# One kernel, two masked attentions: low halves all on VectorE, some row work on ScalarE, GpSimd left with three small operations a chunk

## The chip, the cores and the metric

The kernel runs on one core of a Trainium2 chip. The metric is the device time of one execution in microseconds (us), the median of three runs. Profiles come from single executions of the same program.

## The reference

x has 4096 rows of 128 columns, adj is a 4096 x 4096 matrix of zeros and ones. Four layers follow one another, each added to x:

```
x = x + gnn0(layernorm(x), adj)   # attention A: softmax of masked cosine scores, mean with the own row
x = x + ffn0(layernorm(x))        # 30 steps of tanh, silu, layernorm, 128x128 product
x = x + gnn1(layernorm(x), adj)   # attention B: softmax(q k^T / sqrt(128), masked) v, then elu
x = x + ffn1(layernorm(x))        # gelu(x W1 + b1), one of 8 experts per row: p_e (H Wd[e] + bd[e])
```

A masked softmax row without a neighbour gets the mean of all values (B) or the row itself (A). The change touches the two attentions, and the rounding of the experts' weights, which is done during attention A.

## The kernel before

The function `attention` is run for A and for B. Each attention has 8 chunks of 512 query rows, each chunk 16 steps of 256 keys; a step's tile is 128x1024 (two blocks of 128 keys by 512 queries). A "quad" is four steps; f counts quads through all chunks, st is the step in the quad. Everything that must be precise is split into two float16 halves, high and low, and multiplied by TensorE (PE) in three products.

One step in order: PE computes the scores with six matmuls into one of two PSUM tiles (`scores`, L465 to L467). ScalarE (ACT) takes the exponential into prob (`exps`, L531). VectorE (DVE) multiplies by adj > 0 (`mask`, L611). ACT rounds prob to float16 (`highs`, L538). The low half, prob - hi, is made by DVE for the first three steps of a quad (`lows`, L619) and by GpSimd (POOL) for the fourth (L567). PE multiplies both halves with the values, six matmuls, accumulating in p_o (`values`, L478 to L480).

The order on each engine is written out. PE runs the scores of a step, then the values of the step three before it (LAG). ACT runs the exponential of a step, then the high half of the step before; DVE the mask of a step, then the low half of the step before. Prob, hi and lo are rings of four tiles. SP loads adj, two steps a transfer, four transfers ahead.

When a chunk is done, its end is spread over the next chunk's steps. At step 3 DVE copies the sums from PSUM (`leave`, L626); after step 5 PE turns them into rows (`to_rows`, L490) in PSUM tile p_r; from step 6 on DVE runs one part of `finish` at each step, after that step's mask and low half. In A: small 128x4 operations at steps 6 to 9 (L639 to L651), scaling of x by row factors at step 10 (L658, four 128x128 tiles), division and sum at step 11 (L664, four tiles), statistics of the new rows at step 12 (L167, two). In B: two small ones at 6 and 7, division at step 8 (L686, four tiles), rows without neighbours at 9 (L691, four tiles), elu at 10 to 14 (L696, an exponential by ACT L542, L699, L702), statistics at 15. POOL inverts the statistics at the chunk's end (`invert_rows`, three 128x4 operations, L176 to L181), behind its fourth low half. The last chunk's end has nothing beside it.

In A POOL also scales, rounds and subtracts an eighth of the experts' weights per chunk, six operations on 128x512 and 128x64 tiles (`split_weights`, L579 to L590).

Of the kernel before, what the change touches and what calls it, by code (L numbers as in the profile page):

```python
# [392 lines left out]
def attention(k, tag, adj, adj_in):  # L393
# [8 lines left out]
    LAG = 3  # L402
    POOL_STEP = 3
    QUADS = STEPS // 4
    LEAVE, TO_ROWS, FINISH = 3, 5, 6
    adj_dram = k.io["adj_t"]
    with ExitStack() as ctx:
# [8 lines left out]
        p_r = k.ps(tag + "p_r", [P, 2, 512], ctx)  # L416
        names = ("s_ready", "exp_ready", "masked", "hi_ready", "lo_ready", "lo_pool_ready", "o_ready", "gathered_ready",
                 "r_ready", "post", "row_part", "x_done", "split" if is_a else "elu_exp")
# [7 lines left out]
        def wait_split(eng, f, st):  # L426

            if st == POOL_STEP:
                eng.wait_ge(s["lo_pool_ready"], f + 1)
            else:  # L430
                eng.wait_ge(s["lo_ready"], 3 * f + st + 1)

# [6 lines left out]
        r_row = [p_r[:, t // 2, 129 * (t % 2):129 * (t % 2) + D] for t in range(TPC)]  # L439
        den = p_r[:, :, 0:258].rearrange("p b (t e) -> p b t e", e=129)[:, :, :, D]  # L440

        @block.sync
# [13 lines left out]
        def _(pe):  # L456
# [27 lines left out]
            def to_rows(c):  # L484

                pe.wait_ge(s["gathered_ready"], c + 1)
                if exists(c - 1):
                    pe.wait_ge(s["post"], c)
# [37 lines left out]
        def _(act):  # L526
# [8 lines left out]
            def highs(f, st):  # L535
                act.wait_ge(s["masked"], 4 * f + st + 1)
                wait_used(act, f, st)
                nc.scalar.copy(hi[st][:], prob[st][:]).then_inc(s["hi_ready"], 1)  # L538

            def elu(c):  # L540
# [3 lines left out]
            def chunk(c, first):  # L544

                for q in range(QUADS):
                    f = QUADS * c + q
                    for st in range(4):
                        exps(f, st)
                        if st > 0:  # L550
                            highs(f, st - 1)
                        elif exists(f - 1):
                            highs(f - 1, 3)
                        if not is_a and not first and 4 * q + st == FINISH + 5:
                            elu(c - 1)

            peeled(act, CHUNKS, chunk)
            highs(QUADS * CHUNKS - 1, 3)
            if not is_a:
                elu(CHUNKS - 1)  # L560

        @block.gpsimd
        def _(pool):
            def lows(f):
                pool.wait_ge(s["hi_ready"], 4 * f + POOL_STEP + 1)
                wait_used(pool, f, POOL_STEP)
                nc.gpsimd.tensor_tensor(lo[POOL_STEP][:], prob[POOL_STEP][:], hi[POOL_STEP][:],  # L567
                                        ALU.subtract).then_inc(s["lo_pool_ready"], 1)

            def split_weights(c, part):  # L570

                def eighths(tensors, width):
                    return [t[:, ds(width // CHUNKS * c, width // CHUNKS)] for t in tensors]

                flat = [w[:].rearrange("p c e d -> p (c e d)") for w in (k.wd, k.wd_hi, k.wd_lo)]
                wd, wd_hi, wd_lo = eighths(flat, HC * E * D)
                w1, w1_hi, w1_lo = eighths((k.w1, k.w1_hi, k.w1_lo), HID)
                if part == 0:
                    nc.gpsimd.tensor_tensor(wd, wd, k.e_scale[:, 1:2].broadcast_to([P, HC * E * D // CHUNKS]),  # L579
                                            ALU.mult).then_inc(s["split"], 1)  # L580
                    nc.gpsimd.tensor_tensor(w1, w1, k.e_scale[:, 3:4].broadcast_to([P, HID // CHUNKS]),
                                            ALU.mult).then_inc(s["split"], 1)
                elif part == 1:
                    pool.wait_ge(s["split"], 4 * c + 2)
                    nc.gpsimd.tensor_copy(wd_hi, wd).then_inc(s["split"], 1)
                    nc.gpsimd.tensor_copy(w1_hi, w1).then_inc(s["split"], 1)
                elif part == 2:
                    pool.wait_ge(s["split"], 4 * c + 4)
                    nc.gpsimd.tensor_tensor(wd_lo, wd, wd_hi, ALU.subtract)
                    nc.gpsimd.tensor_tensor(w1_lo, w1, w1_hi, ALU.subtract)  # L590

            def chunk(c, first):
                for q in range(QUADS):
                    lows(QUADS * c + q)
                    if is_a:
                        split_weights(c, q)
                if not first:
# [6 lines left out]
        def _(dve):  # L604
# [16 lines left out]
            def leave(c, par):  # L621

                dve.wait_ge(s["o_ready"], STEPS * (c + 1))
                if exists(c - 1):
                    dve.wait_ge(s["r_ready"], c)
                nc.vector.tensor_copy(gathered[:], p_o[par][:]).then_inc(s["gathered_ready"], 1)  # L626

# [3 lines left out]
            def finish_a(c, part):  # L631
# [16 lines left out]
                elif part == 3:  # L648
# [5 lines left out]
                                                   ALU.mult, ALU.mult).then_inc(s["row_part"], 1)  # L654
                elif part == 4:
                    dve.wait_ge(s["row_part"], 7 * c + 7)
                    for t in range(TPC):
                        last = nc.vector.tensor_scalar(rows[:, 0, t, :], tile(c, t), x_factor[:, t:t + 1],  # L658
                                                       offset[:, t:t + 1], ALU.mult, ALU.add)
                    last.then_inc(s["x_done"], 1)  # L660
                elif part == 5:
                    dve.wait_ge(s["x_done"], c + 1)
                    for t in range(TPC):
# [3 lines left out]
                elif part == 6:  # L667
                    dve.wait_ge(s["post"], c + 1)
                    measure_rows(k, x_stats, c)

            def finish_b(c, part):
# [8 lines left out]
                elif part == 1:  # L680
                    dve.wait_ge(s["x_done"], 5 * c + 1)
                    nc.vector.reciprocal(inv_den, some_den).then_inc(s["x_done"], 1)
                elif part == 2:
                    dve.wait_ge(s["x_done"], 5 * c + 2)
                    for t in range(TPC):
                        last = nc.vector.tensor_scalar(total[:, t, :], r_row[t], inv_den[:, t:t + 1], None, ALU.mult)  # L686
                    last.then_inc(s["post"], 1)
                elif part == 3:
                    dve.wait_ge(s["post"], c + 1)
                    for t in range(TPC):  # L690
# [3 lines left out]
                elif part == 4:  # L694
                    dve.wait_ge(s["x_done"], 5 * c + 3)
                    nc.vector.tensor_scalar(negative, att, 0.0, None, ALU.min).then_inc(s["row_part"], 1)  # L696
# [3 lines left out]
                elif part == 8:  # L700
                    dve.wait_ge(s["x_done"], 5 * c + 4)
                    nc.vector.scalar_tensor_tensor(x, total, -1.0, x, ALU.add, ALU.add).then_inc(s["x_done"], 1)  # L702
                elif part == 9:
                    dve.wait_ge(s["x_done"], 5 * c + 5)
                    measure_rows(k, x_stats, c)
# [3 lines left out]
            def chunk(c, par):  # L709
                for q in range(QUADS):  # L710
                    for st in range(4):
# [3 lines left out]
                        elif exists(QUADS * c + q - 1):  # L715
                            lows(QUADS * c + q - 1, 3)
                        if exists(c - 1):
                            if 4 * q + st == LEAVE:
                                leave(c - 1, 1 - par)
                            if 4 * q + st >= FINISH:  # L720
                                finish(c - 1, 4 * q + st - FINISH)

# [5 lines left out]
            lows(QUADS * CHUNKS - 1, 3)  # L728
            leave(CHUNKS - 1, 1)
            for part in range(STEPS - FINISH):  # L730
# [1252 lines left out]
```

## Time and profile before

| | us |
|---|---|
| median of three runs | 1438.46 (1437.83 to 1439.5) |
| the profiled execution's time | 1437.77 |
| its span, first to last instruction | 1435.9 |
| DVE busy of the span | 1258.8 (88%) |
| PE busy | 1301.5 (91%) |
| ACT busy | 1093.5 (76%) |
| POOL busy | 738.1 (51%) |

Attention A lies at about 76 to 441 us of the span, attention B at 900 to 1263 us; the 30 steps of ffn0 lie between them, the experts behind. A row of the timeline gives start, duration, engine, line, operation, what it writes and reads, shapes and count, and in brackets the idle time before it and what ended that. "Busy" of two instructions that overlap in the engine's pipeline is counted once.

### The profile page before, as it was taken

What the parts mean: (1) busy time and instruction counts of PE and PEld (TensorE: products, weight loads), DVE (VectorE), ACT (ScalarE), POOL (GpSimd) and SP (SyncE); (2) the same over time, 40 slices, a digit from 0 to 9 for tenths busy, and PEclk for the clock granted to TensorE, in tenths of its full rate; (3) what the DMA queues carried; (4) which work ended last, traced back from release to release, by engine and by line L of the source; (5) the groups of instructions that cost most, each with busy time, mean ns of one, the idle gap of its engine ahead of it and who ended that gap; (6) DMA issues with size and microseconds to landing.
All of it is one profiled execution on the core that took longest, in us unless ns stands there. A gap on an engine that the chain in (4) does not pass through costs nothing. (4 is left out here: it accounts for less than half of the span.)

```text
span 1435.9 us, 27702 instructions
## 1 busy us (share of the span) xinstructions
PE 1301.5 (91%) x7722; PEld 809.9 (56%) x7782; DVE 1258.8 (88%) x2260; ACT 1093.5 (76%) x1741; POOL 738.1 (51%) x780
## 2 busy tenths in 40 slices
PE   5589999999995999999999996999999999878695
PEld 4434444444442888899999983344444444334474
DVE  5779999999997999999999998789999999876363
ACT  5567777776763999999999985777888777664573
POOL 3234555455543888888888882123323334226154
PEclk9789999999997999999999998999999999988898
DMA  7035555555526993000000002455555555102330
GB/s 261 1 136 190 202 177 188 191 204 179 193 96 191 335 335 94 0 0 0 0 0 0 0 0 118 150 202 184 197 190 190 204 182 197 58 23 98 97 94 22
DMA packets 64679, 185.93 MB, mean 129 GB/s; under 512 B 4190, under 2 KB 46434, under 8 KB 48116
## 3 DMA queue, kind: packets, MB, share of 16 engines
q1 hardware_dynamic: 61236, 178.40, 36.3%
q0 software_dynamic: 2816, 6.37, 1.3%
q10 hardware_dynamic: 576, 0.53, 0.1%
q8 instruction: 26, 0.43, 0.1%
q14 instruction: 25, 0.20, 0.0%
HBM read 144.71 MB, written 41.09 MB: 129 GB/s over the span
## 5 line engine op out<-in xcount | busy, mean ns | idle before, releaser
L932 PE MATMUL r_p_y<-w_ffn,r_z_t 128*128 128x128 f32 x1920 | 253.1, 275 | 5.1 <-DVE x_rows L1041 1.7
L932 PEld LDWEIGHTS r_p_y<-w_ffn,r_z_t 128*128 128x128 f32 x1920 | 253.1, 192 | 6.9
L567 POOL TENSOR_TENSOR b_lo<-b_prob,b_hi 128x1024 f16<-128x1024 f32 x32 | 79.9, 2498 | 268.9 <-ACT b_hi L538 268.9
L611 DVE SCALAR_TENSOR_TENSOR b_prob<-b_adj,b_prob 128x1024 f32<-128x1024 int32 x128 | 188.2, 1474 | 24.4 <-ACT b_prob L531 24.1
L1004 DVE BATCH_NORM_STATS2 r_parts<-r_z 128x6 f32<-128x256 f32 x480 | 205.8, 520 | 1.3 <-ACT r_z L956 1.3
L1054 POOL TENSOR_TENSOR r_stat<-r_stat,r_minus_half 128x8 f32<-128x8 f32 x120 | 196.3, 1636 | 9.4
L611 DVE SCALAR_TENSOR_TENSOR a_prob<-a_adj,a_prob 128x1024 f32<-128x1024 int32 x128 | 182.2, 1424 | 19.9 <-ACT a_prob L531 19.9
L531 ACT ACTIVATE b_prob<-b_p_s,shift,g_unit 128x1024 f32<-128x1024 f32 x128 | 154.0, 1203 | 52.1 <-PE b_p_s L467 51.8
L997 DVE SCALAR_TENSOR_TENSOR r_h<-r_tanh,r_p_y 128x512 f32<-128x512 f32 x240 | 186.8, 778 | 1.6 <-ACT r_tanh L952 1.5
L531 ACT ACTIVATE a_prob<-a_p_s 128x1024 f32<-128x1024 f32 x128 | 131.0, 1023 | 73.5 <-PE a_p_s L467 73.5
L567 POOL TENSOR_TENSOR a_lo<-a_prob,a_hi 128x1024 f16<-128x1024 f32 x32 | 81.6, 2549 | 181.5 <-ACT a_hi L538 181.5
L952 ACT ACTIVATE r_tanh<-r_p_y 128x512 f32<-128x512 f32 x240 | 144.5, 602 | 17.8 <-PE r_p_y L910 17.8
L538 ACT CAST a_hi<-a_prob 128x1024 f16<-128x1024 f32 x128 | 133.0, 1039 | 27.6 <-DVE a_prob L611 26.2
L956 ACT ACTIVATE r_z<-r_h 128x512 f32<-128x512 f32 x240 | 151.2, 630 | 3.4 <-DVE r_h L997 3.4
L921 PE MATMUL r_p_t<-early,r_z_unit 128*128 128x128 f32 x960 | 149.0, 278 | 0.0
L960 ACT COPY r_z_t<-r_p_t 128x512 f32<-128x512 f32 x240 | 140.3, 584 | 6.5 <-PE r_p_t L921 6.5
L538 ACT CAST b_hi<-b_prob 128x1024 f16<-128x1024 f32 x128 | 132.6, 1036 | 14.6 <-DVE b_prob L611 14.0
L1012 DVE TENSOR_TENSOR r_z_unit<-r_z,r_stat 128x384 f32<-128x384 f32 x240 | 137.8, 575 | 2.2 <-POOL r_stat L1054 2.2
L619 DVE TENSOR_TENSOR a_lo<-a_prob,a_hi 128x1024 f16<-128x1024 f32 x96 | 128.2, 1336 | 0.0
L619 DVE TENSOR_TENSOR b_lo<-b_prob,b_hi 128x1024 f16<-128x1024 f32 x96 | 116.6, 1215 | 0.8
L478 PE MATMUL a_p_o<-a_hi,row_hi 128*128 128x512 f16 x256 | 97.3, 380 | 15.0 <-DVE a_lo L619 14.3
L921 PEld LDWEIGHTS r_p_t<-early,r_z_unit 128*128 128x128 f32 x960 | 105.0, 141 | 9.1 <-issue 1.3
(307 smaller groups left out, 2925.5 us busy)
## 6 DMA issues: line engine op xcount, KB each, us to landing
a_adj<-in_adj_t SPq DMA_DIRECT2D x64, 1024.0 KB, 4.8
b_adj<-in_adj_t SPq DMA_DIRECT2D x64, 1024.0 KB, 4.8
sorted_rows<-blank SPq DMA_DIRECT2D x7, 4160.0 KB, 32.7
e_got<-sorted_rows SPq DMA_DIRECT2D x36, 130.0 KB
sorted_rows<-blank SPq DMA_DIRECT2D x1, 4290.0 KB, 34.5
x_rows<-in_x SPq DMA_DIRECT2D x4, 512.0 KB, 7.4
wd_raw<-in_wd SPq DMA_DIRECT2D x1, 2048.0 KB
late<-in_late SPq DMA_DIRECT2D x1, 756.0 KB
```

The lines of the kernel that those rows point to most:

```text
L531: nc.scalar.activation(prob[st][:], p_s[st % 2][:], ACT.Exp, bias=0.0 if is_a else k.shift[:, 0:1], scale=1.0 / UNIT ** 2 if is_a else k.g ...
L538: nc.scalar.copy(hi[st][:], prob[st][:]).then_inc(s["hi_ready"], 1)
L567: nc.gpsimd.tensor_tensor(lo[POOL_STEP][:], prob[POOL_STEP][:], hi[POOL_STEP][:], ALU.subtract).then_inc(s["lo_pool_ready"], 1)
L611: nc.vector.scalar_tensor_tensor(prob[st][:], adj[transfer % ADJ][:, st % 2, :], 0.0, prob[st][:], ALU.is_gt, ALU.mult).then_inc(s["masked ...
L619: nc.vector.tensor_tensor(lo[st][:], prob[st][:], hi[st][:], ALU.subtract).then_inc(s["lo_ready"], 1)
L921: last = nc.tensor.transpose(p_t[g % TB][:, P * t:P * t + P], z_unit[g][:, D * t:D * t + D], k.ident[:])
L932: last = nc.tensor.matmul(out[:, D * t:D * t + D], z_t[g % R][:, P * t:P * t + P], k.w_ffn[:], start=False, stop=(t == TPC - 1), skip_grou ...
L952: nc.scalar.activation(tanh[g % R][:], p_y[g % YB][:], ACT.Tanh).then_inc(s["tanh_ready"], 1)
L956: nc.scalar.activation(z[g][:], h[g % R][:], ACT.Silu).then_inc(s["z_ready"], 1)
L997: nc.vector.scalar_tensor_tensor(h[g % R][:], tanh[g % R][:], 0.01, p_y[g % YB][:], ALU.mult, ALU.add)\
L1004: last = nc.vector.bn_stats(parts[g // 2][:, TPC // 2 * (g % 2) + i, :], tiles(z[g])[:, 2 * i:2 * i + 2, :].rearrange("p t d -> p d t"))
L1054: nc.gpsimd.tensor_tensor(stat[m][:, 1, :], stat[m][:, 0, :], minus_half[:], ALU.pow)\
```

## The change

The low halves of all four steps of a quad go to DVE; POOL's `lows` is gone, and with it a semaphore of its own. `leave` goes from DVE to ACT, at the same step 3. In A the scaling of x goes from DVE (step 10) to ACT (step 10, behind that step's exponential and high half); DVE's division and sum is spread over steps 11 and 12, two tiles each, the statistics come at step 13. In B the division goes from DVE (step 8) to ACT (step 8); the rows without neighbours are spread over steps 9 and 10, and the rest comes one step later (elu's exponential at step 12), the statistics at 15 as before. The weights are no longer scaled in place: ACT writes the high half with the scale (step 13 of each chunk of A, 128x512 and 128x64), DVE the low half in one operation each (step 15). POOL keeps `invert_rows` alone. ACT's loop now has two chunks in its body, as those of PE and DVE had.

```diff
         def wait_split(eng, f, st):
-            if st == POOL_STEP:
-                eng.wait_ge(s["lo_pool_ready"], f + 1)
-            else:
-                eng.wait_ge(s["lo_ready"], 3 * f + st + 1)
+            eng.wait_ge(s["lo_ready"], 4 * f + st + 1)
...
+            def leave(c, par):
+                act.wait_ge(s["o_ready"], STEPS * (c + 1))
...
+                nc.scalar.copy(gathered[:], p_o[par][:]).then_inc(s["gathered_ready"], 1)
+            def scale_x(c):
+                act.wait_ge(s["row_part"], 7 * c + 7)
...
+                for t in range(TPC):
+                    last = nc.scalar.activation(rows[:, 0, t, :], k.x[:, ds(TPC * c + t, 1), :], ACT.Identity,
+                                                bias=small[:, 5, t:t + 1], scale=small[:, 4, t:t + 1])
+            def divide(c):
+                act.wait_ge(s["x_done"], 6 * c + 2)
+                for t in range(TPC):
+                    last = nc.scalar.activation(rows[:, 3, t, :], r_row[t], ACT.Copy, scale=small[:, 1, t:t + 1])
...
+            def weights_high(c):
+                (wd, wd_hi, _), (w1, w1_hi, _) = eighths(c)
+                nc.scalar.activation(wd_hi, wd, ACT.Copy, scale=k.e_scale[:, 1:2])
+                nc.scalar.activation(w1_hi, w1, ACT.Copy, scale=k.e_scale[:, 3:4]).then_inc(s["split"], 1)
...
+                        now = 4 * q + st
+                        if exists(c - 1):
+                            if now == LEAVE:
+                                leave(c - 1, 1 - par)
+                            if is_a and now == FINISH + 4:
+                                scale_x(c - 1)
+                            if not is_a and now == FINISH + 2:
+                                divide(c - 1)
+                            if not is_a and now == FINISH + 6:
+                                elu(c - 1)
+                        if is_a and now == STEPS - 3:
+                            weights_high(c)
...
         def _(pool):
-            def lows(f):
...
-            def split_weights(c, part):
...
             def chunk(c, first):
-                for q in range(QUADS):
-                    lows(QUADS * c + q)
-                    if is_a:
-                        split_weights(c, q)
                 if not first:
                     invert_rows(k, x_stats, pool, c - 1)
...
             def lows(f, st):
-                if st == POOL_STEP:
-                    return
...
+            def weights_low(c):
+                (wd, wd_hi, wd_lo), (w1, w1_hi, w1_lo) = eighths(c)
+                dve.wait_ge(s["split"], c + 1)
+                nc.vector.scalar_tensor_tensor(wd_lo, wd, k.e_scale[:, 1:2], wd_hi, ALU.mult, ALU.subtract)
+                nc.vector.scalar_tensor_tensor(w1_lo, w1, k.e_scale[:, 3:4], w1_hi, ALU.mult, ALU.subtract)
```

## Rows read from the trace of the kernel before

**Rows 1.** Busy by engine in windows, one chunk of A, one of B, to_rows to to_rows

```profile
core 0: us, PE busy (x) PEld busy (x) DVE busy (x) ACT busy (x) POOL busy (x), PEclk, DMA share, GB/s
178.14:222.42 44.28, 42.67 (x201) 19.52 (x200) 42.47 (x46) 31.59 (x34) 23.42 (x14) 1.00 0.53 189
...
999.91:1043.62 43.71, 42.94 (x201) 19.33 (x200) 41.99 (x44) 34.98 (x34) 14.39 (x8) 1.00 0.55 193
```

**Rows 2.** Timeline of PE, both attentions

```profile
116.92 0.38 PE L478 MATMUL a_p_o<-a_hi,row_hi 128*128 128x512 f16 x1 [0.36 <-DVE a_lo L619]
...
222.42 1.05 PE L490 MATMUL a_p_r<-late,a_gathered 128*128 128x129 f32 x8
223.31 0.38 PE L465 MATMUL a_p_s<-mov_hi,sta_hi 128*128 x1
...
243.32 0.39 PE L478 MATMUL a_p_o<-a_hi,row_hi 128*128 128x512 f16 x1 [0.40 <-DVE a_lo L619]
...
249.86 0.38 PE L478 MATMUL a_p_o<-a_hi,row_hi 128*128 128x512 f16 x1 [1.19 <-DVE a_lo L619]
...
908.39 0.39 PE L478 MATMUL b_p_o<-b_hi,row_hi 128*128 128x512 f16 x1 [0.93 <-DVE b_lo L619]
...
956.32 1.05 PE L490 MATMUL b_p_r<-wv_aug,b_gathered 128*128 128x129 f32 x8
```

**Rows 3.** Timeline of DVE in a chunk of A

```profile
212.10 2.11 DVE L611 SCALAR_TENSOR_TENSOR a_prob<-a_adj,a_prob 128x1024 f32<-128x1024 int32 x1 [0.96 <-ACT a_prob L531]
...
215.27 1.21 DVE L611 SCALAR_TENSOR_TENSOR a_prob<-a_adj,a_prob 128x1024 f32<-128x1024 int32 x1
216.41 1.21 DVE L619 TENSOR_TENSOR a_lo<-a_prob,a_hi 128x1024 f16<-128x1024 f32 x1
...
229.03 0.15 DVE L640 TENSOR_SCALAR a_small<-a_p_r 128x4 f32<-128x4 f32 x1
...
232.64 2.08 DVE L647 TENSOR_TENSOR a_small<-a_small,rstd 128x4 f32<-128x4 f32 x1
...
241.94 1.21 DVE L619 TENSOR_TENSOR a_lo<-a_prob,a_hi 128x1024 f16<-128x1024 f32 x1
243.08 1.11 DVE L664 SCALAR_TENSOR_TENSOR x_rows<-a_p_r,a_small,a_rows 128x128 f32 x4
...
246.31 0.75 DVE L167 BATCH_NORM_STATS2 x_stats<-x_rows  x2
```

**Rows 4.** Timeline of POOL in A

```profile
210.50 2.63 POOL L567 TENSOR_TENSOR a_lo<-a_prob,a_hi 128x1024 f16<-128x1024 f32 x1 [6.12 <-ACT a_hi L538]
...
215.59 1.76 POOL L181 TENSOR_TENSOR rstd<-a_variance,minus_half 128x4 f32 x1 [0.19 <-POOL a_variance L179]
...
431.40 2.12 POOL L567 TENSOR_TENSOR a_lo<-a_prob,a_hi 128x1024 f16<-128x1024 f32 x1 [5.64 <-ACT a_hi L538]
```

**Rows 5.** Groups by line, DVE, 140 to 400 us (a_) and 960 to 1240 us (b_)

```profile
L611 DVE SCALAR_TENSOR_TENSOR a_prob<-a_adj,a_prob 128x1024 f32<-128x1024 int32 x95 | 135.1, 1422 | 10.8 <-ACT a_prob L531 10.8
L619 DVE TENSOR_TENSOR a_lo<-a_prob,a_hi 128x1024 f16<-128x1024 f32 x71 | 93.5, 1316 | 0.0
...
L611 DVE SCALAR_TENSOR_TENSOR b_prob<-b_adj,b_prob 128x1024 f32<-128x1024 int32 x103 | 153.4, 1494 | 10.6 <-ACT b_prob L531 10.6
...
L699 DVE SCALAR_TENSOR_TENSOR b_rows<-b_rows 128x512 f32<-128x512 f32 x6 | 4.1, 678 | 0.0
L696 DVE TENSOR_SCALAR b_rows<-b_rows 128x512 f32<-128x512 f32 x7 | 2.9, 417 | 0.0
```

**Rows 6.** Timeline of ACT, in A and in ffn0

```profile
224.89 1.02 ACT L531 ACTIVATE a_prob<-a_p_s 128x1024 f32<-128x1024 f32 x1 [1.52 <-PE a_p_s L467]
...
600.83 0.39 ACT L967 ACTIVATE r_z_unit<-r_z,r_stat 128x128 f32<-128x128 f32 x1
601.12 0.57 ACT L960 COPY r_z_t<-r_p_t 128x512 f32<-128x512 f32 x1
```

**Rows 7.** Groups by line, whole span: exponentials of B, low halves of the experts

```profile
L531 ACT ACTIVATE b_prob<-b_p_s,shift,g_unit 128x1024 f32<-128x1024 f32 x128 | 154.0, 1203 | 52.1 <-PE b_p_s L467 51.8
...
L1822 DVE SCALAR_TENSOR_TENSOR e_hid_lo<-e_hid,e_scale,e_hid_hi 128x512 f16<-128x512 f32 x40 | 29.8, 750 | 24.0 <-ACT e_hid_hi L1789 23.5 <-issue 0.5
```

More of the change, by code:

```diff
@@ L402, in attention @@
     LAG = 3
-    POOL_STEP = 3
     QUADS = STEPS // 4
@@ L416, in attention @@
         p_r = k.ps(tag + "p_r", [P, 2, 512], ctx)
-        names = ("s_ready", "exp_ready", "masked", "hi_ready", "lo_ready", "lo_pool_ready", "o_ready", "gathered_ready",
+        names = ("s_ready", "exp_ready", "masked", "hi_ready", "lo_ready", "o_ready", "gathered_ready",
                  "r_ready", "post", "row_part", "x_done", "split" if is_a else "elu_exp")
@@ L440, in attention, with eighths @@
         den = p_r[:, :, 0:258].rearrange("p b (t e) -> p b t e", e=129)[:, :, :, D]
+        def eighths(c):
+            flat = [w[:].rearrange("p c e d -> p (c e d)") for w in (k.wd, k.wd_hi, k.wd_lo)]
+            return [[t[:, ds(width // CHUNKS * c, width // CHUNKS)] for t in tensors]
+                    for tensors, width in ((flat, HC * E * D), ((k.w1, k.w1_hi, k.w1_lo), HID))]
         @block.sync
@@ L487, in to_rows @@
                 if exists(c - 1):
-                    pe.wait_ge(s["post"], c)
+                    pe.wait_ge(s["post"], 2 * c if is_a else c)
                 for t in range(TPC):
@@ L538, in highs @@
                 nc.scalar.copy(hi[st][:], prob[st][:]).then_inc(s["hi_ready"], 1)
+            def leave(c, par):
+                act.wait_ge(s["o_ready"], STEPS * (c + 1))
+                if exists(c - 1):
+                    act.wait_ge(s["r_ready"], c)
+                nc.scalar.copy(gathered[:], p_o[par][:]).then_inc(s["gathered_ready"], 1)
+            def scale_x(c):
+                act.wait_ge(s["row_part"], 7 * c + 7)
+                if exists(c - 1):
+                    act.wait_ge(s["post"], 2 * c)
+                for t in range(TPC):
+                    last = nc.scalar.activation(rows[:, 0, t, :], k.x[:, ds(TPC * c + t, 1), :], ACT.Identity,
+                                                bias=small[:, 5, t:t + 1], scale=small[:, 4, t:t + 1])
+                last.then_inc(s["x_done"], 1)
+            def divide(c):
+                act.wait_ge(s["x_done"], 6 * c + 2)
+                for t in range(TPC):
+                    last = nc.scalar.activation(rows[:, 3, t, :], r_row[t], ACT.Copy, scale=small[:, 1, t:t + 1])
+                last.then_inc(s["post"], 1)
             def elu(c):
@@ L542, in elu, with chunk @@
                 nc.scalar.activation(rows[:, 2], rows[:, 1], ACT.Exp).then_inc(s["elu_exp"], 1)
-            def chunk(c, first):
+            def weights_high(c):
+                (wd, wd_hi, _), (w1, w1_hi, _) = eighths(c)
+                nc.scalar.activation(wd_hi, wd, ACT.Copy, scale=k.e_scale[:, 1:2])
+                nc.scalar.activation(w1_hi, w1, ACT.Copy, scale=k.e_scale[:, 3:4]).then_inc(s["split"], 1)
+            def chunk(c, par):
                 for q in range(QUADS):
@@ L553, in chunk @@
                             highs(f - 1, 3)
-                        if not is_a and not first and 4 * q + st == FINISH + 5:
-                            elu(c - 1)
-            peeled(act, CHUNKS, chunk)
-            highs(QUADS * CHUNKS - 1, 3)
-            if not is_a:
+                        now = 4 * q + st
+                        if exists(c - 1):
+                            if now == LEAVE:
[8 more added lines that the diff above has]
+                            weights_high(c)
+            chunk(0, 0)
+            chunk(1, 1)
+            with act.Fori(1, CHUNKS // 2) as cc:
+                chunk(2 * cc, 0)
+                chunk(2 * cc + 1, 1)
+            highs(QUADS * CHUNKS - 1, 3)
+            leave(CHUNKS - 1, 1)
+            if is_a:
+                scale_x(CHUNKS - 1)
+            else:
+                divide(CHUNKS - 1)
                 elu(CHUNKS - 1)
@@ L563, in _ @@
         def _(pool):
-            def lows(f):
[L565 to L568, printed above, removed]
-            def split_weights(c, part):
[L572 to L590, printed above, removed]
             def chunk(c, first):
-                for q in range(QUADS):
-                    lows(QUADS * c + q)
-                    if is_a:
-                        split_weights(c, q)
                 if not first:
@@ L619, in lows @@
                 nc.vector.tensor_tensor(lo[st][:], prob[st][:], hi[st][:], ALU.subtract).then_inc(s["lo_ready"], 1)
[L621 to L626, printed above, removed]
+            def weights_low(c):
[3 more added lines that the diff above has]
+                nc.vector.scalar_tensor_tensor(w1_lo, w1, k.e_scale[:, 3:4], w1_hi, ALU.mult, ALU.subtract)
             def tile(c, t):
@@ L654, in finish_a @@
                                                    ALU.mult, ALU.mult).then_inc(s["row_part"], 1)
[L655 to L661, printed above, removed]
+                elif part in (5, 6):
                     dve.wait_ge(s["x_done"], c + 1)
-                    for t in range(TPC):
+                    for t in range(2 * part - 10, 2 * part - 8):
                         last = nc.vector.scalar_tensor_tensor(tile(c, t), r_row[t], inv_den[:, t:t + 1],
@@ L666, in finish_a @@
                     last.then_inc(s["post"], 1)
-                elif part == 6:
-                    dve.wait_ge(s["post"], c + 1)
+                elif part == 7:
+                    dve.wait_ge(s["post"], 2 * c + 2)
                     measure_rows(k, x_stats, c)
@@ L680, in finish_b @@
                 elif part == 1:
-                    dve.wait_ge(s["x_done"], 5 * c + 1)
+                    dve.wait_ge(s["x_done"], 6 * c + 1)
                     nc.vector.reciprocal(inv_den, some_den).then_inc(s["x_done"], 1)
[L683 to L688, printed above, removed]
+                elif part in (3, 4):
                     dve.wait_ge(s["post"], c + 1)
-                    for t in range(TPC):
+                    for t in range(2 * part - 6, 2 * part - 4):
                         last = nc.vector.scalar_tensor_tensor(att[:, t, :], k.v_mean[:], k.empty[:, ds(TPC * c + t, 1)],
@@ L693, in finish_b @@
                     last.then_inc(s["x_done"], 1)
-                elif part == 4:
-                    dve.wait_ge(s["x_done"], 5 * c + 3)
+                elif part == 5:
+                    dve.wait_ge(s["x_done"], 6 * c + 4)
                     nc.vector.tensor_scalar(negative, att, 0.0, None, ALU.min).then_inc(s["row_part"], 1)
@@ L700, in finish_b @@
                 elif part == 8:
-                    dve.wait_ge(s["x_done"], 5 * c + 4)
+                    dve.wait_ge(s["x_done"], 6 * c + 5)
                     nc.vector.scalar_tensor_tensor(x, total, -1.0, x, ALU.add, ALU.add).then_inc(s["x_done"], 1)
                 elif part == 9:
-                    dve.wait_ge(s["x_done"], 5 * c + 5)
+                    dve.wait_ge(s["x_done"], 6 * c + 6)
                     measure_rows(k, x_stats, c)
@@ L716, in chunk @@
                             lows(QUADS * c + q - 1, 3)
[L717 to L721, printed above, removed]
+                        if exists(c - 1) and 4 * q + st >= FINISH:
+                            finish(c - 1, 4 * q + st - FINISH)
+                        if is_a and 4 * q + st == STEPS - 1:
+                            weights_low(c)
             chunk(0, 0)
@@ L728, in _ @@
             lows(QUADS * CHUNKS - 1, 3)
-            leave(CHUNKS - 1, 1)
             for part in range(STEPS - FINISH):
```

## The prediction

> **What bounds the kernel now.** I first looked at how busy each engine is in one chunk of either attention [rows 1]. A chunk of A takes 44.28 us; TensorE (PE) is busy 42.67 of them and VectorE (DVE) 42.47, ScalarE (ACT) 31.59, GpSimd (POOL) 23.42. In B it is 43.71 us with 42.94, 41.99, 34.98 and 14.39. So PE leads, DVE runs beside it almost without a gap, ACT has room, and the TensorE clock is granted in full (1.00, the 2.4 GHz level).
>
> Next, what a chunk would cost PE if it never waited, from PE's timeline [rows 2]. In the first chunk of B nothing of an earlier chunk is left to finish, and PE goes from the first values product (908.39, half way through step 3) to to_rows (956.32, after step 5 of the next chunk): 18.5 steps in 47.93 us, 2.59 us a step. Sixteen steps are 41.45, to_rows adds 0.89 (222.42 to 223.31): 42.34 us. So PE loses 1.94 us in a chunk of A and 1.37 in one of B. The same timeline shows where: values products start late at 243.32 and 249.86, idle 0.40 and 1.19, both released by DVE's low half; each start slips about 0.16 more, because a matmul lasts 0.38 but the next normally starts 0.216 after it. That makes 1.91 of the 1.94.
>
> Then, why DVE is late [rows 3, 4]. A mask alone takes 1.21; the one at 212.10 takes 2.11, and it lies under POOL's low half (210.50 to 213.13). At 232.64 a 128x4 operation takes 2.08 where its like take 0.15 (229.03). By groups [rows 5], masks average 1.42 in A and 1.49 in B, A's low halves 1.32. Back to back, 1024-wide operations start every 1.14 (215.27 to 216.41; 241.94 to 243.08). POOL's work thus costs DVE nearly what it takes from it.
>
> **The change part by part.** The bound stays PE's 42.34 a chunk, plus what it waits; so I count by how much DVE's low halves come late.
>
> *The margin.* Scores that begin at 223.31 give an exponential at 224.89 [rows 2, 6], 1.58 later. Values of that step start 3.5 steps later, at 9.07; PE starts 0.17 behind the end of the low half (241.94 + 1.21, then 243.32), so that must end by 8.90. Undelayed: the next step's exponential at 4.17, 1.02 long, its mask 1.14, then the low half 1.21: 7.54. The margin is 1.36 in A, 1.17 in B, where an exponential takes 1.20 [rows 7].
>
> *Low halves of the fourth step on DVE.* Four per chunk, 1.14 each: 4.6 us more. A DVE step is now always mask and low half, 2.28 against PE's 2.59: 0.31 of lateness is regained each step. POOL's long operations go, and with them the excess on masks, 16 x 0.21 in A and 16 x 0.28 in B (3.4 and 4.5), A's low halves (12 x 0.11 = 1.3) and the blocked 128x4 operation (1.9). DVE's work per chunk of A becomes 32 x 1.14 + small ones 0.6 + divisions 1.04 + statistics 0.68 + weights 0.76 = 39.6, under PE's 42.34.
>
> *leave on ACT.* 0.57 for a 128x512 copy out of PSUM [rows 6]. ACT's spare time per step is 2.59 - 31.59/16 = 0.62 in A, and 2.59 - (34.98 - 0.6 for elu)/16 = 0.44 in B. It lies two steps before to_rows and hides; without cover it would be 0.1 in B. DVE is relieved of one such copy.
>
> *Four tiles scaled or divided on ACT.* No row has Identity with two row operands or a row tile out of PSUM. Nearest is L967, 128x128 with one row factor: 0.39 long, the next starts after 0.29 [rows 6]. From below 0.15 a tile (a mere 128x4 operation), from above 0.57 (a 128x512 copy). I take 0.29, as the shape is the same: 1.17 for four. Queued behind them on ACT is the next exponential, late by 1.17 - 0.62 = 0.55 in A, 1.17 - 0.44 = 0.73 in B; for it wait a mask and the low half behind it. The scores two steps on don't notice. The semaphore that ACT waits for comes from small DVE operations of the step before, which end ahead of ACT's high half; I price that wait at 0, and at 0.2 if DVE is late there.
>
> *A's account.* Lateness at step 11 is 0.55. Each of steps 11 and 12 adds two tiles, 0.52, less 0.31: 0.76, 0.97. Statistics (0.75 long, next start 0.07 earlier: 0.68) make 1.34 at step 14; step 14 regains to 1.03. The weights' low half is a 128x512 operation like L1822, 0.75 [rows 7], with a 128x64 one about 0.76 by starts: 1.48 at step 16. Over the margin by 0.12, call it 0.13 of stall; then nothing is added until step 11 of the next chunk. The weights' high half on ACT at step 13 (about 0.8, bounds 0.57 and 1.5) makes an exponential 0.2 late, at worst 0.9, less than DVE already is. Saved per chunk: 1.94 - 0.13 = 1.81, in seven chunks 12.7 us.
>
> *B's account.* 0.73 at step 9; two steps of two tiles: 0.94, 1.15; the minimum (0.42 long, 0.35 by starts) 1.19 at step 12; 0.88; then two 128x512 operations (0.68 long, 0.61) 1.18 and 1.48; statistics 1.85 at step 16. Stall 1.85 - 1.17 = 0.68. Elu's exponential waits at ACT about as long as before. Saved: 0.69, in seven chunks 4.8 us.
>
> *First chunk and ends.* In A's first chunk POOL's work makes PE wait too; the larger wait (116.92) is 0.36 + 0.16, saved 0.5. When the last scores are done nothing hides the last low half: POOL needs 2.12 (431.40, [rows 4]), DVE 1.21, but on DVE weights or statistics stand ahead of it; half of 0.91, 0.45 in each attention: 0.9. Behind the last chunk, ACT's four tiles take 1.26 with a hop, DVE's 1.11 before: 0.2 lost over both. The first chunk of B and everything outside the attentions stay, and no engine there waits for anything moved.
>
> *Sum.* 12.7 + 4.8 + 0.5 + 0.9 - 0.2 = 18.7 us. The profiled execution took 1437.77 (span 1435.9): 1419.1. The median of before lies 0.69 above the profiled one: 1419.8.
>
> **The rivals.**
>
> *ACT's tiles are dearer.* With lateness x after them, stall is x + 0.93 - 1.36 in A and x + 1.12 - 1.17 in B. At 0.39 a tile (no overlap) x is 0.94 and 1.12, stalls 0.51 and 1.07: savings 10.0 + 2.1 + 1.2, time 1425.2. At 0.57 x is 1.66 and 1.85, stalls 1.23 and 1.80: 5.0 - 3.0 + 0.9, time 1435.6. For it: no such row. Against: L967's 0.29. At 0.15 x is 0 and 0.16, stalls 0 and 0.11: 13.6 + 8.8 + 1.4, time 1414.7.
>
> *DVE's long operations aren't POOL's doing.* If masks keep 1.42 and 1.49 and A's low halves 1.32 (with adj's transfers, say, as cause), a chunk of A holds 16 x (1.42 + 1.32 - 0.14) + 3.1 = 44.7 us of DVE, one of B 16 x (1.49 + 1.21 - 0.14) + 3.5 = 44.5: DVE is the bound, 0.4 and 0.8 over today's, slower by 8.4, time 1446.9. It decides where mask and low half together need over 2.57 us in A, 2.51 in B. For it: DVE gets 4.6 us more per chunk. Against: every operation of rows 3 that starts clear of POOL's large ones takes 1.21.
>
> *POOL's small operations hold DVE up.* invert_rows now runs right behind the statistics, when DVE is latest. If its longest, 1.76 (215.59, [rows 4]), shut DVE out, lateness is 1.34 + 1.76 at A's step 14 and 3.24 at 16, 3.61 in B: stalls 1.88 and 2.44, savings 0.4 - 7.5 + 1.2, time 1444.4. Against: mask and low half at 215.27 and 216.41 lie beside that very operation and start 1.14 apart [rows 3]. The Trainium skill (SBUF — State Buffer, the section on SBUF's two separate sides) says that a VectorE operation with two SBUF inputs and a GpSimd operation share a pair of ports under an exclusive lock: whichever starts first keeps it for its whole instruction, the other blocks fully. By that rule a small operation that gets there first would hold DVE as in this rival; the trace agrees with the lock for POOL's large operations (2.11 at 212.10), but shows the small one as the one that waits.
>
> **How the numbers follow.** Likeliest, the account: 0.58, own range 1414 to 1424. Dearer tiles, 1424 to 1436: 0.26, of which 0.04 end within 0.2% (2.9 us, about what a measurement of this kernel can tell from no change). DVE's operations long anyway: 0.06. POOL's small ones in the way: 0.04. Still faster than 1414, no stall left at all: 0.06. The range 1414 to 1435 leaves out the last three and little more. Faster 0.86, same 0.04, slower 0.10.
>
> **What would show it.** Chunks of A from to_rows to to_rows near 42.5 us, of B near 43.0. Masks and low halves at 1.21 throughout. POOL under 5 us a chunk. One late values product at each chunk's end, none elsewhere. Four tiles on ACT starting 0.29 apart, no gap at `scale_x` before its first tile. It is wrong if the 128x1024 operations of DVE stay above 1.3, if an exponential starts over 1 us late behind ACT's tiles, or if PE waits for scores' tiles instead of low halves.

## The result, and the profile after

The changed kernel takes 1416.07 us (median of 4 runs, 1413.44 to 1417.24) against 1438.14 (4 runs) before: ratio 0.9844, interval 0.9827 to 0.9862, or 22.1 us less. Forecast were 1419.8, between 1414 and 1435, on the faster side at 0.86. The profiled execution of after, 1413.44 (span 1411.6), is the lowest of its four and 24.3 under the profiled one of before. Split by stretches of the span (the recurrence is the 30 steps of ffn0), these 24.3 are:

```
stretch of the span                                    before     after    difference
start to A's first scores                               76.44     73.87     -2.57
A, first scores to the recurrence's first DVE work     366.88    353.56    -13.32
recurrence and the normalisation ahead of B            457.21    456.30     -0.91
B, first scores to the experts                         363.25    356.19     -7.06
experts and end                                        172.12    171.68     -0.44
```

The code ahead of A's first scores is the same in both, and over nine profiled runs of this study they start anywhere between 72.75 and 76.55; those 2.57 us are not the change's. The attentions give 20.4, where 18.7 was forecast. First, one chunk of each by engine, over the stretches that [rows 1] show of before (the same columns: length, busy time of each engine, PE's clock, DMA):

```profile
171.94:214.53 42.59, 42.54 (x201) 19.59 (x200) 40.03 (x48) 34.21 (x40) 18.95 (x6) 1.00 0.54 198
983.17:1025.68 42.51, 42.50 (x201) 19.69 (x200) 40.20 (x43) 36.09 (x39) 11.72 (x4) 1.00 0.55 198
```

A chunk of A has gone from 44.28 to 42.59, one of B from 43.71 to 42.51, against the floor of 42.34 that the prediction read off PE. DVE does four low halves more and is still busy 2.4 and 1.8 less. Its groups, as in [rows 5] (behind the bar: busy us, mean ns, then the idle time before):

```profile
L634 DVE TENSOR_TENSOR a_lo<-a_prob,a_hi 128x1024 f16<-128x1024 f32 x99 | 121.0, 1222 | 0.0
L628 DVE SCALAR_TENSOR_TENSOR a_prob<-a_adj,a_prob 128x1024 f32<-128x1024 int32 x98 | 120.0, 1224 | 15.6 <-ACT a_prob L533 14.1
...
L628 DVE SCALAR_TENSOR_TENSOR b_prob<-b_adj,b_prob 128x1024 f32<-128x1024 int32 x91 | 111.3, 1223 | 12.9 <-ACT b_prob L533 12.9
L634 DVE TENSOR_TENSOR b_lo<-b_prob,b_hi 128x1024 f16<-128x1024 f32 x91 | 111.2, 1222 | 0.0
```

Masks that averaged 1422 and 1494 ns now take 1224 and 1223. On PE, one values product a chunk is still clearly late, by too little for the profile to show as idle; A's and B's:

```profile
205.46 0.39 PE L480 MATMUL a_p_o<-a_hi,row_hi 128*128 128x512 f16 x1
...
1016.61 0.39 PE L480 MATMUL b_p_o<-b_hi,row_hi 128*128 128x512 f16 x1
```

The matmul ahead of 205.46 starts at 205.03, so this start is 0.43 later where 0.216 is the rule, 0.21 lost; at 1016.61 it is 0.17. Another in A loses 0.03, at 200.06. Reckoned the same way, the two late products of [rows 2] lost 0.56 and 1.35. A chunk of B before, not shown there, lost 1.34 at four values products. These are the two largest, 0.52 and 0.53:

```profile
1023.55 0.39 PE L478 MATMUL b_p_o<-b_hi,row_hi 128*128 128x512 f16 x1 [0.36 <-POOL b_lo L567]
...
1037.14 0.39 PE L478 MATMUL b_p_o<-b_hi,row_hi 128*128 128x512 f16 x1 [0.37 <-DVE b_lo L619]
```

The first waited for GpSimd's own low half: in B part of the loss was GpSimd being late itself, not VectorE being held up by it.

ACT's timeline has the moved tiles (start, length, instruction, idle time before):

```profile
227.28 1.02 ACT L533 ACTIVATE a_prob<-a_p_s 128x1024 f32<-128x1024 f32 x1 [0.63 <-PE a_p_s L469]
...
229.14 1.65 ACT L555 ACTIVATE a_rows<-x_rows,a_small 128x128 f32 x4
230.69 1.00 ACT L533 ACTIVATE a_prob<-a_p_s 128x1024 f32<-128x1024 f32 x1
...
421.64 1.65 ACT L555 ACTIVATE a_rows<-x_rows,a_small 128x128 f32<-128x128 f32 x4 [2.26 <-DVE a_small L665]
...
1033.25 1.20 ACT L533 ACTIVATE b_prob<-b_p_s,shift,g_unit 128x1024 f32<-128x1024 f32 x1 [0.45 <-PE b_p_s L469]
...
1035.29 1.14 ACT L563 ACTIVATE b_rows<-b_p_r,b_small 128x128 f32<-128x128 f32 x4
1036.30 1.23 ACT L533 ACTIVATE b_prob<-b_p_s,shift,g_unit 128x1024 f32<-128x1024 f32 x1
```

A's four occupy ACT for 1.55 us (229.14 to 230.69), B's for 1.01: 0.39 and 0.25 a tile, where 0.29 was taken for both.

### The profile page after: what moved, and what is told of

The parts are those of the page before. It is cut to its first block and busy times, and to the rows that moved or that the text cites. A ratio compares the mean times of both kernels' runs of the same rounds, so it can differ in the third digit from the quotient of the medians.

```text
span 1411.6 us, 27642 instructions
## 1 busy us (share of the span) xinstructions
PE 1297.1 (92%) x7782; PEld 811.1 (57%) x7782; DVE 1231.0 (87%) x2260; ACT 1124.5 (80%) x1837; POOL 626.7 (44%) x668
## 5 line engine op out<-in xcount | busy, mean ns | idle before, releaser
L1005 DVE BATCH_NORM_STATS2 r_parts<-r_z 128x6 f32<-128x256 f32 x480 | 199.0, 492 | 1.0 <-ACT r_z L957 1.0
L176 POOL TENSOR_TENSOR b_variance<-x_stats,inv_d 128x4 f32<-128x4 f32 x8 | 54.7, 6836 | 302.6 <-DVE x_stats L167 302.6
L998 DVE SCALAR_TENSOR_TENSOR r_h<-r_tanh,r_p_y 128x512 f32<-128x512 f32 x240 | 180.2, 751 | 1.8 <-ACT r_tanh L953 1.8
L628 DVE SCALAR_TENSOR_TENSOR b_prob<-b_adj,b_prob 128x1024 f32<-128x1024 int32 x128 | 156.6, 1223 | 26.9 <-ACT b_prob L533 26.8
L628 DVE SCALAR_TENSOR_TENSOR a_prob<-a_adj,a_prob 128x1024 f32<-128x1024 int32 x128 | 156.7, 1224 | 24.9 <-ACT a_prob L533 23.0
L634 DVE TENSOR_TENSOR a_lo<-a_prob,a_hi 128x1024 f16<-128x1024 f32 x128 | 156.4, 1222 | 0.0
L634 DVE TENSOR_TENSOR b_lo<-b_prob,b_hi 128x1024 f16<-128x1024 f32 x128 | 156.3, 1221 | 0.0
L176 POOL TENSOR_TENSOR a_variance<-x_stats,inv_d 128x4 f32<-128x4 f32 x8 | 34.2, 4272 | 252.4 <-DVE x_stats L167 156.7
L1013 DVE TENSOR_TENSOR r_z_unit<-r_z,r_stat 128x384 f32<-128x384 f32 x240 | 131.0, 547 | 2.2 <-POOL r_stat L1055 2.2
```

The source lines that it names most:

```text
L628: nc.vector.scalar_tensor_tensor(prob[st][:], adj[transfer % ADJ][:, st % 2, :], 0.0, prob[st][:], ALU.is_gt, ALU.mult).then_inc(s["masked ...
L998: nc.vector.scalar_tensor_tensor(h[g % R][:], tanh[g % R][:], 0.01, p_y[g % YB][:], ALU.mult, ALU.add)\
L1005: last = nc.vector.bn_stats(parts[g // 2][:, TPC // 2 * (g % 2) + i, :], tiles(z[g])[:, 2 * i:2 * i + 2, :].rearrange("p t d -> p d t"))
```

## The experiments

Each was timed beside fresh runs of the kernel before, and its ratio and difference are against these: 1435.83 (11 runs) for the first four, 1436.21 (9 runs) for the last three.

**The fourth low half on DVE, alone.** Before, with `lows` on DVE for all four steps; GpSimd keeps the rounding of the weights, at the same place in the chunk.

```diff
-            if st == POOL_STEP:
-                eng.wait_ge(s["lo_pool_ready"], f + 1)
-            else:
-                eng.wait_ge(s["lo_ready"], 3 * f + st + 1)
+            eng.wait_ge(s["lo_ready"], 4 * f + st + 1)
...
-                nc.gpsimd.tensor_tensor(lo[POOL_STEP][:], prob[POOL_STEP][:], hi[POOL_STEP][:],
-                                        ALU.subtract).then_inc(s["lo_pool_ready"], 1)
```

> Of the change only this: the fourth step's low half goes from GpSimd to VectorE; weights stay on GpSimd (at the same places of the chunk), row work stays on VectorE. My theory (GpSimd's long operations hold VectorE's masks and low halves up, and late low halves make TensorE wait): in A the weights' six operations still do that, VectorE has 16 x 2.28 + 0.6 + 2.1 + 0.7 + 0.6 = 40.5 us a chunk plus 3 to 4 us of holding, so a chunk of A stays at 43.4 to 44.5 us; a chunk of B falls to 42.8 to 43.1. Time 6 to 12 us below before. Rival one (the late low half is GpSimd's own slowness, 2.1 to 2.8 us against 1.21): A falls as far as in the whole change but for VectorE's row work, to 42.7 or less; time 14 to 18 us below before. Rival two (the gain is the row work taken off VectorE): no gain, both chunks as before or longer, since VectorE gets more to do.

Measured: 1422.54 us, ratio 0.9911 (0.9895 to 0.9928). The same two chunks by windows:

```profile
173.55:217.06 43.51, 42.66 (x202) 19.59 (x200) 42.76 (x51) 31.56 (x33) 12.60 (x10) 1.00 0.55 194
988.91:1031.77 42.86, 42.68 (x201) 19.50 (x200) 41.65 (x49) 34.89 (x34) 14.61 (x4) 1.00 0.55 196
```

Both chunks lie in the ranges; the time is 13.3 under before, a little more than expected. In B this edit is worth 0.86 of the 1.20 a chunk; in A only 0.78 of 1.69. So in A a low half late by GpSimd's own slowness is not the cause, which would have brought the chunk to 42.7; in B it has its part, since the wait of 0.52 for GpSimd's low half is in the 0.86.

**The weights' rounding off GpSimd, alone.** Before, with `split_weights` replaced by `weights_high` on ACT and `weights_low` on DVE as in the change; GpSimd keeps its low half.

```diff
-                    if is_a:
-                        split_weights(c, q)
...
+                        if is_a and 4 * q + st == STEPS - 3:
+                            weights_high(c)
...
+                        if is_a and 4 * q + st == STEPS - 1:
+                            weights_low(c)
```

> Of the change only this: the experts' weights go from GpSimd to ScalarE (high halves) and VectorE (low halves); GpSimd keeps the fourth step's low half, row work stays on VectorE. My theory: in A the long stalls by the weights' operations go (a 128x4 operation at 2.08 us, masks beside them), but one long GpSimd operation per quad stays: a chunk of A at 43.0 to 43.6 us; B unchanged at 43.71. Time 4 to 9 us below before. Rival one (GpSimd's own slowness in the fourth low half): A stays at 44 or above, no gain. Rival two (row work): no gain, A longer by up to 0.8 us as VectorE has the weights' low half on top.

Measured: 1432.71 us, ratio 0.9975 (0.9965 to 0.9986), 3.1 less. A chunk of A averages 43.92, so it gains 0.4; both are less than expected. B stays. DVE's groups in A say why:

```profile
L621 DVE SCALAR_TENSOR_TENSOR w_lo<-late,e_scale,w_hi (+1 forms) x6 | 12.9, 2151 | 0.0
L642 DVE TENSOR_TENSOR a_small<-a_small,rstd 128x4 f32<-128x4 f32 x6 | 12.6, 2092 | 0.0
```

The 128x4 operation, which takes 0.15 when free [rows 3], is held 2.09 as before. The expectation put that hold down to the weights. But in the kernel before, too, GpSimd was making a low half while it lasted (232.64 to 234.72):

```profile
232.11 2.59 POOL L567 TENSOR_TENSOR a_lo<-a_prob,a_hi 128x1024 f16<-128x1024 f32 x1 [5.29 <-ACT a_hi L538]
```

And the smaller of the weights' own low halves (128x64, 0.29 in the changed kernel), now on DVE, is held as well, 2.15. One long operation a quad that stays on GpSimd still finds something on DVE to hold.

**Both, without the row work on ACT.** The two edits above together: all that the change takes from GpSimd, with the gather copy, the scaling and the division left on DVE.

> Both moves off GpSimd together, but the row work (copy of the sums, scaling, division) stays on VectorE at its old steps. My theory: lateness of low halves adds up to 1.8 us in either attention, margins are 1.4 and 1.2: stalls of about 0.4 and 0.6, so 42.7 us a chunk of A and 42.9 of B; time 14 to 18 us below before, that is most of the change's 22. Rival two (row work taken off VectorE is the gain): less than 8 us below before.

Measured: 1418.62 us, ratio 0.9877 (0.9861 to 0.9894), 17.2 less, some 0.78 of the change's 22.1.

```profile
173.13:215.79 42.66, 42.52 (x202) 19.59 (x201) 41.47 (x53) 32.51 (x35) 14.68 (x4) 1.00 0.56 196
985.16:1028.01 42.85, 42.67 (x202) 19.50 (x200) 41.64 (x49) 34.89 (x34) 14.60 (x4) 1.00 0.56 196
```

As expected. In A the single edits gain 0.78 and 0.4 and the pair 1.62: after either one, PE still waits for DVE's low halves (0.86 at 197.32 with the first edit, 0.88 and 0.61 at 203.36 and 214.33 with the second). The row work on ACT is worth the rest, 42.66 to 42.59 in A and 42.85 to 42.51 in B, some 2.9 us over fourteen chunks; which of its three moves gives that was not separated.

**A load on GpSimd that nobody waits for.** The changed kernel, and in each group of four steps one 128x1024 subtraction of constant data on GpSimd, its result unused.

```diff
+                for q in range(QUADS):
+                    pool.wait_ge(s["hi_ready"], 4 * (QUADS * c + q) + 4)
...
+                    nc.gpsimd.tensor_tensor(spare[:], k.wd[:, 0, :, :].rearrange("p e d -> p (e d)"),
+                                            k.wd[:, 1, :, :].rearrange("p e d -> p (e d)"),
+                                            ALU.subtract).then_inc(s["spare"], 1)
```

> The changed kernel, and GpSimd does one more 128x1024 subtraction per quad on its own, of two parts of the experts' weights into a spare tile that nobody reads, at the place of its old low half. No engine waits for it. My theory: it holds VectorE up by 0.9 to 1.4 us each time, 3.6 to 5.6 us a chunk on top of VectorE's 39.6 in A and about 40 in B, so chunks of 43 to 45.5 us and masks that average 1.4 us; time between 1424 and 1460 us. If GpSimd's work is harmless to VectorE (the gain being its own slowness gone, or the row work), the time stays at the changed kernel's 1416 within 3 us, chunks at 42.5.

Measured: 1511.68 us, ratio 1.0537 (1.052 to 1.0555). The direction is right, the size was far too small. A chunk of A by windows, then GpSimd and DVE in it:

```profile
183.61:232.21 48.60, 43.17 (x201) 19.38 (x200) 48.06 (x47) 34.71 (x40) 16.00 (x8) 1.00 0.49 173
```

```profile
193.21 2.96 POOL L619 TENSOR_TENSOR a_spare<-wd_raw 128x1024 f16<-128x1024 f32 x1 [7.43 <-ACT a_hi L541]
```

```profile
193.87 3.38 DVE L642 TENSOR_TENSOR a_lo<-a_prob,a_hi 128x1024 f16<-128x1024 f32 x1
197.24 1.21 DVE L636 SCALAR_TENSOR_TENSOR a_prob<-a_adj,a_prob 128x1024 f32<-128x1024 int32 x1
```

The low half at 193.87 ends at 197.25, 1.1 behind the subtraction's end at 196.17: DVE stood for the whole rest of it and then did its own work. DVE is busy 48.06 of 48.60, where it was 40.03 without the load: some 2.0 for each of the four subtractions, about the 2.12 that such an operation takes on GpSimd with nothing beside it (431.40, [rows 4]). DVE has become the bound, and PE's large waits are for its low halves. Before, the hold cost less since part of it fell into DVE's idle time, 0.96 at 212.10 [rows 3]. So a GpSimd operation that no engine waits for takes the changed kernel from 1416 to 1512 us, through DVE.

**The same place, without reading SBUF.** The changed kernel with a 128x4 subtraction and three fills of 128x1024 on GpSimd there instead.

```diff
+                    nc.gpsimd.tensor_tensor(tiny[:], k.eps[:], k.eps[:], ALU.subtract)
+                    for i in range(3):
+                        last = nc.gpsimd.memset(spare3[i][:], 0.0)
```

> The changed kernel, and GpSimd does per quad one 128x4 subtraction and then fills three spare 128x1024 float32 tiles with zeros, which nobody reads; no engine waits for it. The fills read nothing. If any long GpSimd operation holds VectorE up, masks and low halves lengthen as beside the idle subtraction (averages 1.3 to 1.6 us there) and the time is 1440 us or more. If only operations that read from SBUF do (the Trainium skill, SBUF — State Buffer, section on SBUF's two separate sides, says of a VectorE operation with two SBUF inputs that it competes only with a GpSimd operation that reads SBUF), masks and low halves stay at 1.21 to 1.25 us beside them, chunks at 42.5 to 42.8 us, the time at 1416 within 4 us.

Measured: 1414.64 us, ratio 0.9851 (0.9836 to 0.9866), chunks of 42.59 and 42.52: no cost. GpSimd, then DVE beside it:

```profile
224.09 2.72 POOL L622 MEMSET a_spare<- 128x1024 f32 x3
```

```profile
224.02 1.22 DVE L644 TENSOR_TENSOR a_lo<-a_prob,a_hi 128x1024 f16<-128x1024 f32 x1
225.36 1.23 DVE L638 SCALAR_TENSOR_TENSOR a_prob<-a_adj,a_prob 128x1024 f32<-128x1024 int32 x1
226.50 1.22 DVE L644 TENSOR_TENSOR a_lo<-a_prob,a_hi 128x1024 f16<-128x1024 f32 x1
```

Masks and low halves keep 1.22 under fills that last 2.72 together. So GpSimd being busy does not hold DVE up; the long subtraction, which reads SBUF, did, and the fills, which read nothing, did not. The two differ also in what they compute and in the length of one (some 0.9 us a fill), so that it is the reading is argued, not shown, by this pair. The Trainium skill says so (SBUF — State Buffer, the section on SBUF's two separate sides: two-input DVE operations contend only with a GpSimd operation that reads SBUF); these two runs agree, with 3.38 and 1.22 us for a low half.

**Smaller pieces, earlier.** The changed kernel with the weights' rounding at step 5 instead of 13 and 15, ACT's four tiles as two and two in successive steps, and the last chunk's scaling and division on DVE.

```diff
-                            if is_a and now == FINISH + 4:
-                                scale_x(c - 1)
-                            if not is_a and now == FINISH + 2:
-                                divide(c - 1)
+                            if is_a and now in (FINISH + 4, FINISH + 5):
+                                scale_x(c - 1, now - FINISH - 4)
+                            if not is_a and now in (FINISH + 2, FINISH + 3):
+                                divide(c - 1, now - FINISH - 2)
...
-                        if is_a and 4 * q + st == STEPS - 1:
+                        if is_a and 4 * q + st == TO_ROWS:
                             weights_low(c)
```

> The changed kernel with what its stalls come from spread: the weights' two halves at step 5, where ScalarE and VectorE wait for to_rows anyway (instead of steps 13 and 15), ScalarE's four tiles two and two at steps 10 and 11 (A) and 8 and 9 (B), and behind the last chunk VectorE scales and divides itself. My theory (lateness that adds up from step 8 or 10 on to the chunk's end): lateness stays under 1 us in A and about 1.1 in B, under both margins, so no late values product; chunks of 42.35 to 42.42 us in both, the ends 1 to 1.5 us shorter; time 3 to 5 us below the changed kernel's 1416, so 1411 to 1413. If the last 0.2 us a chunk are something else (a loop's turn, a weight load), chunks stay at 42.5 to 42.6 and the time at 1414 to 1416.

Measured: 1411.24 us, ratio 0.9824 (0.9811 to 0.9838).

```profile
174.79:217.12 42.33, 42.33 (x201) 19.77 (x200) 40.47 (x48) 33.99 (x40) 6.95 (x3) 1.00 0.56 199
983.43:1025.76 42.33, 42.33 (x201) 19.75 (x200) 40.30 (x43) 36.02 (x39) 10.87 (x3) 1.00 0.57 199
```

As expected. Both chunks are at the floor: PE is busy for all of them. The median is the lowest of the study, though its ratio's interval overlaps that of the change; it is the chunks, 0.26 and 0.18 shorter, that tell the two apart. The edit has three parts. In B only the split of ACT's tiles bears on a chunk; in A the weights' place may have its share, which was not separated.

**The two forms of ACT's tile exchanged.** The changed kernel without the offset in A and with a constant added in B.

```diff
-...ACT.Identity, bias=small[:, 5, t:t + 1], scale=small[:, 4, t:t + 1])
+...ACT.Copy, scale=small[:, 4, t:t + 1])
...
-...ACT.Copy, scale=small[:, 1, t:t + 1])
+...ACT.Identity, bias=k.shift[:, 0:1], scale=small[:, 1, t:t + 1])
```

> Only the price of ScalarE's tiles: in A the scaling is Copy with one row factor and leaves out the added offset (rows are not shifted by their mean); in B the division is Identity with a bias operand (3.5 is added). In the changed kernel A's tiles (Identity, bias operand, out of SBUF) start 0.39 us apart, B's (Copy, out of PSUM) 0.25. If the bias operand makes the difference: A's tiles 0.29 apart, B's 0.36 to 0.40; chunk of A 42.45, of B 42.65 to 42.8. If the source does (SBUF against PSUM): A's stay at 0.37 to 0.39, B's at 0.25 to 0.27, chunks unchanged at 42.59 and 42.51.

Measured: 1414.38 us (2 runs), ratio 0.9849 (0.9831 to 0.9867), chunks of 42.33 and 42.88. A's tiles, then B's:

```profile
229.32 1.28 ACT L555 ACTIVATE a_rows<-x_rows,a_small 128x128 f32 x4
230.50 1.00 ACT L533 ACTIVATE a_prob<-a_p_s 128x1024 f32<-128x1024 f32 x1
...
1034.24 1.50 ACT L563 ACTIVATE b_rows<-b_p_r,shift,b_small 128x128 f32<-128x128 f32 x4
1035.62 1.22 ACT L533 ACTIVATE b_prob<-b_p_s,shift,g_unit 128x1024 f32<-128x1024 f32 x1
```

Four occupy 1.18 in A (0.295 each) and 1.38 in B (0.345). With the change's 0.39 and 0.25 that makes 0.095 for the form that adds, in both attentions, and 0.045 for a tile from SBUF rather than PSUM; whether the function or its added operand costs the 0.095 was not separated. It is enough to take A to the floor and to put 0.37 on a chunk of B. So the form that adds is the main cost, as the first branch of the expectation had it; but B's tiles stayed under its 0.36, and both chunks moved further than it said.

## Why the prediction was right

*The floor.* Worked out as 42.34 from steps of 2.59; the spread version stands at 42.33 in both attentions.

*DVE's long operations are GpSimd's doing.* Right, and shown from both sides: masks at 1224 ns with the load gone, and a load without purpose brings 3.38 us low halves. The rival of 1446.9 falls. The prediction left out that in B one late product a chunk waited for GpSimd itself (0.52 of the 1.37); its sum took B's loss as a whole, so the time does not suffer.

*Four low halves more fit on DVE.* Right: 40.03 busy in A where 39.6 was summed.

*ACT's tiles.* Mis-sized, in opposite directions. A step (2.59) behind the exponential at 227.28 the next one is due at 229.87; it starts at 230.69, late by 0.82, where 0.55 was taken. In B it is due at 1035.84 and starts at 1036.30, late by 0.46, where 0.73 was taken. What ACT had to spare in those steps was 0.73 (1.55 - 0.82) and 0.55 (1.01 - 0.46), not 0.62 and 0.44. The rival of dearer tiles was right for A and wrong for B; it priced both alike.

*The stalls.* Chunk less floor is 0.25 in A (0.13 forecast) and 0.17 in B (0.68). With the tiles as measured, the account would give 0.82 + 0.93 - 1.36 = 0.39 in A and 0.46 + 1.12 - 1.17 = 0.41 in B. So in both it carried lateness to step 16 that PE did not meet, 0.14 and 0.24; which of its terms was too large was not separated.

*The sum.* Term by term, in us saved, from the starts of to_rows in the two profiled executions (rounded):

```
term                                   forecast   measured
seven chunks of A                          12.7       11.9
seven chunks of B                           4.8        8.2
stalls in A's first chunk                   0.5        1.0
last low halves, A and B                    0.9        0.3
ends, A and B                              -0.2       -0.8
PE's clock at the starts, A and B             -       -0.3
the two attentions                         18.7       20.4
```

So the mechanism is the forecast one, but that the sum comes this close is in part luck: the errors have opposite signs, and B's chunks are the largest. That the median lies 3.7 under the forecast, more than these 1.7, can't be split by one profile of each kernel: in the profiled pair the stretches that the change leaves alone give another 3.9, and the median of after lies 2.6 above its profiled execution.

*First chunks and ends.* Mixed. A's first chunk had three late products that the change removed (0.36 at 95.58, 0.08 at 103.44, 0.52 at 116.92); the prediction counted only the largest. Up to the first to_rows A gained 1.8 and B lost 1.1, and the rest of that is PE's clock. The windows over PE's first 13.5 us in each attention, of before and then of after, show another granted clock (last columns: clock, DMA share, GB/s):

```profile
76.44:90.00 13.56, 12.64 (x48) 5.08 (x49) 8.79 (x8) 9.90 (x10) 0.30 (x1) 0.84 0.28 88
900.53:914.00 13.47, 12.54 (x50) 4.95 (x51) 9.25 (x8) 11.02 (x11) 0.59 (x1) 0.89 0.31 99
```

```profile
73.87:87.40 13.53, 12.61 (x52) 5.20 (x53) 9.61 (x9) 10.56 (x11) 0.00 (x0) 0.90 0.36 109
883.73:897.20 13.47, 12.54 (x45) 4.90 (x46) 8.12 (x8) 10.20 (x10) 0.00 (x0) 0.81 0.29 86
```

It rose from 0.84 to 0.90 in A and fell from 0.89 to 0.81 in B. While it is at its lower level (1.2 GHz) the matmuls start 0.43 apart instead of 0.216; counted over these, A gained 0.85 and B lost 1.14, which nearly cancels. Over all nine profiled executions A's lay between 0.81 and 0.90, and the 0.90 of after is the highest. B's was 0.79 to 0.81 in the six kernels that have both moves off GpSimd and 0.84 to 0.89 in the other three, so B's loss may belong to the change. What makes the clock come in earlier or later there was not tested. The ends, from the last to_rows on, lost 0.52 and 0.29, where 0.2 over both was taken: A's four tiles at 421.64 last 1.65 and nothing hides them. The last low half, moved to DVE, gained 0.09 and 0.24, not 0.45 each.

*GpSimd's small operations.* The rival that they hold DVE up falls. But "POOL under 5 us a chunk" was wrong: 18.95 and 11.72. GpSimd, then DVE beside it:

```profile
1014.50 8.92 POOL L176 TENSOR_TENSOR b_variance<-x_stats,inv_d 128x4 f32<-128x4 f32 x1 [30.52 <-DVE x_stats L167]
1023.50 1.06 POOL L179 TENSOR_TENSOR b_variance<-b_variance,eps 128x4 f32<-128x4 f32 x1
```

```profile
1014.19 1.22 DVE L628 SCALAR_TENSOR_TENSOR b_prob<-b_adj,b_prob 128x1024 f32<-128x1024 int32 x1
...
1022.13 1.23 DVE L634 TENSOR_TENSOR b_lo<-b_prob,b_hi 128x1024 f16<-128x1024 f32 x1
1023.26 1.23 DVE L628 SCALAR_TENSOR_TENSOR b_prob<-b_adj,b_prob 128x1024 f32<-128x1024 int32 x1
```

A 128x4 operation is "busy" for 8.92 us while eight DVE operations run at 1.22 to 1.23. With the idle load of the fourth experiment, right behind a long subtraction, the same operation in A takes 0.20:

```profile
220.67 0.20 POOL L176 TENSOR_TENSOR a_variance<-x_stats,inv_d 128x4 f32<-128x4 f32 x1
```

So it is the one that waits, as the prediction read from [rows 3, 4], and its waiting counts as busy time. Its result is first read after the attention (L189, from 1240.0), so it costs nothing.

## What to carry to other kernels

Price work on GpSimd by what it does to VectorE: here a long subtraction there took about its own length out of a VectorE that had no gap, even though nobody wanted its result, while fills and 128x4 operations cost it nothing. Where two loads hold an engine up and the next engine waits only past a margin, taking one away may give little, and both more than the sum; count lateness against the margin, not busy time. Spread what is moved to a third engine over several steps in pieces that fit its spare time there, and leave it where it was after the last step, where nothing hides it.

## What was not expected of the hardware

- A GpSimd operation of 128x4 waited 8.92 us through eight back-to-back two-input DVE operations, which it did not slow (1.22 to 1.23 us; 1.21 in [rows 3]).
- On a DVE without gaps the hold was whole: 3.38 us for a 1.2 us low half under a subtraction that GpSimd shows as 2.96 us.
- ACT started 128x128 tiles every 0.25 us as scaled copies out of PSUM and 0.295 out of SBUF, and every 0.345 and 0.39 where it also added.
- The granted clock over the first 13.5 us of an attention lay between 0.79 and 0.90 in nine profiled executions, in A between 0.81 and 0.90 with the same work ahead of it.
